# Second LayerNorm of a per-image mixer: order of the rounds on four engines

## The edit

VectorE does the inverse and the product of block t-1 in round t, behind the sum of the same block, in place of block t-2; from round 4 a key-value sum stands between them. ScalarE's `x3` copy stands ahead of the square of its round and no longer behind the root, and its key-value work comes one round sooner. TensorE's transposes and key-value products come one round sooner, so that its loop has 11 rounds in place of 12, and VectorE's 8 in place of 9. No instruction is added or taken away.

```diff
@@ -1055,21 +1055,21 @@
                     mm.then_inc(kv_acc, 1)


-                for t in range(NT // 4 + 5):
+                for t in range(NT // 4 + 4):
                     if t < NT // 4:
                         rows_back(t)
                     if 2 <= t < NT // 4 + 2:
                         image_rows(t - 2)
-                    if t >= 5:
-                        g = t - 5
+                    if t >= 4:
+                        g = t - 4
                         pe.wait_ge(ln2_out, groups_done + g + 1)
                         pe.wait_ge(ones_out, groups_done + g + 1)
                         for s in range(4):
                             mm = pe.transpose(ps[:, g, s * T2:(s + 1) * T2], tk_tile[0:T2, 4 * g + s, :],
                                               eye[0:T2, 0:T2])
                         mm.then_inc(x3_mm, 1)
-                    if t >= 6:
-                        kv(t - 6)
+                    if t >= 5:
+                        kv(t - 5)

                 for t in range(KV_AHEAD, KV_JOBS + KV_LAG):
                     if t < KV_JOBS:
@@ -1266,11 +1266,18 @@
                         .then_inc(kv_stdd, 1)


+                def x3_copy(g):
+
+                    act.wait_ge(x3_mm, groups_done + g + 1)
+                    act.activation(x3[:, g * CH:(g + 1) * CH], bank(g, CH), ACT.Copy).then_inc(x3_out, 1)
+
                 for t in range(NT // 4 + 2):
                     if t in (1, 3, 4):
                         rows_copy({1: 4, 3: 5, 4: 6}[t])
-                    if t >= 6:
-                        kv_deviation(t - 6)
+                    if 5 <= t < NT // 4 + 1:
+                        kv_deviation(t - 5)
+                    if t >= 2:
+                        x3_copy(t - 2)
                     if t < NT // 4:
                         act.wait_ge(x2_out, groups_done + t + 1)
                         if t >= 2:
@@ -1279,13 +1286,9 @@
                     if 1 <= t <= NT // 4:
                         act.wait_ge(ln2_sum, groups_done + t)
                         deviations(act, t - 1, t, ln2_std)
-                    if t >= 2:
-                        g = t - 2
-                        act.wait_ge(x3_mm, groups_done + g + 1)
-                        act.activation(x3[:, g * CH:(g + 1) * CH], bank(g, CH), ACT.Copy).then_inc(x3_out, 1)
-                    if t >= 4:
-                        kv_square(t - 4)
-                        kv_copy(t - 4)
+                    if 3 <= t < NT // 4 + 1:
+                        kv_square(t - 3)
+                        kv_copy(t - 3)


                 for t in range(3, KV_JOBS):
@@ -1443,7 +1446,7 @@
                     norm_values(dve, t, v_dve)


-                for t in range(NT // 4 + 2):
+                for t in range(NT // 4 + 1):
                     if t < len(VT_DVE):
                         rows_copy(VT_DVE[t])
                     if t < NT // 4:
@@ -1454,8 +1457,10 @@
                         a = t - 1
                         dve.wait_ge(ln2_sq, groups_done + a + 1)
                         squares_sum(dve, a, sq[0:T2, a % 2, :], ln2_sum)
-                    if t >= 2:
-                        g = t - 2
+                    if t >= 4:
+                        kv_squares_sum(t - 4)
+                    if t >= 1:
+                        g = t - 1
                         dve.wait_ge(ln2_std, groups_done + g + 1)
                         inverses(dve, g, g + 1, ln2_rstd)
                         dve.wait_ge(ln2_rstd, groups_done + g + 1)
@@ -1465,9 +1470,7 @@
                             ln_rstd[0:T2, g * 8:(g + 1) * 8].unsqueeze(2).broadcast_to([T2, 8, C - 1]), ALU.mult)\
                            .then_inc(ln2_out, 1)
                     if t >= 5:
-                        kv_squares_sum(t - 5)
-                    if t >= 6:
-                        kv_inverse(t - 6)
+                        kv_inverse(t - 5)


                 for t in range(4, KV_JOBS + 2):
```

## The program it belongs to

```python
def _forward(x, ...):                      # after a depthwise 3x3 convolution; x is (images, 56, 56, 64), f32
    x = x + _afno(_ln(x, n1_g, n1_b), ...) # spectral mixing; ends with an inverse transform along the rows
    x = _ln(x, n2_g, n2_b)                 # the second LayerNorm: over the 64 channels of each pixel
    h = x.reshape(Bx, Hx * Wx, C)
    # _galerkin: q, k, v = linear(h); k and v are normalised over the 8 elements of each head,
    # kv = sum over tokens of k^T v, then q @ kv @ wo
    x = x + _galerkin(h, wq, bq, wk, bk, wv, bv, lnk_g, lnk_b, lnv_g, lnv_b, wo, bo)
    x = _ln(x, n3_g, n3_b)
    return x + gelu(x @ w_up.T + b_up) @ w_down.T + b_down
```

## Where the time went without the edit

| | before |
|---|---|
| time, median of 3 runs (lowest to highest) | 366.77 us (364.03 to 409.1) |
| the profiled execution: its time / span | 365.17 us / 363.4 us |
| TensorE busy | 335.6 us (92%) |
| VectorE busy | 241.8 us (67%) |
| ScalarE busy | 220.2 us (61%) |
| GpSimd busy | 90.9 us (25%) |
| chain that ended last, by engine | PE 76%, DVE 12%, ACT 5%, issue 2%, DMA 2% |
| spans of the 8 cores | 360.5 to 363.4 us |

### Its profile

The page is one execution under the profiler, slowest core; times in us unless marked ns, Lnnn a source line. Parts: engine busy times, 40 slices in busy tenths (PEclk is TensorE's granted clock), DMA queues, the critical chain, the costliest instruction groups (busy, mean ns, idle before and its releaser), DMA issues.

```text
span 363.4 us, 6963 instructions; the slowest of 8 cores (360.5 to 363.4 us)
## 1 busy us (share of the span) xinstructions
PE 335.6 (92%) x2702; PEld 206.7 (57%) x2702; DVE 241.8 (67%) x442; ACT 220.2 (61%) x451; POOL 90.9 (25%) x105
## 2 busy tenths in 40 slices
PE   0999999999988998999989999999997998999994
PEld 0579952248656885434553993237865887444431
DVE  4978568875798958998455457885589776912111
ACT  1179447860489949656365647772168967775660
POOL 2325999400005811334300000000002660110000
PEclk9999999999999999999999999999998999999998
DMA  7831061000000000001010034000000000000111
GB/s 157 272 123 60 14 146 28 0 2 2 0 2 1 4 0 2 0 0 78 0 51 27 17 89 106 2 2 2 2 0 1 3 0 2 0 0 2 77 51 52
DMA packets 4896, 12.48 MB, mean 34 GB/s; under 512 B 896, under 2 KB 3712, under 8 KB 4608
## 3 DMA queue, kind: packets, MB, share of 16 engines
q1 hardware_dynamic: 4864, 12.04, 11.5%
HBM read 5.50 MB, written 3.21 MB: 24 GB/s over the span
## 4 chain that ended last, share of the span: by engine, by line
PE 76%; DVE 12%; ACT 5%; issue 2%; DMA 2%; SPq 0%; DVEq 0%
PE ps L1125 10%; PE ps L1139 10%; PE ps L942 8%; PE ps L957 7%; PE ps L1037 5%; PE ps L1053 4%; PE ps L925 4%; PE ps L1004 3%; PE ps L527 3%; PE ps L1016 3%; PE ps L1044 2%; DMA xin<-in_x_dram 2%; PE ps L1026 2%; DVE tk L1462 2%; PE ps L873 2%
## 5 line engine op out<-in xcount | busy, mean ns | idle before, releaser
L1331 ACT ACTIVATE big<-ps,up_b 128x448 f32<-128x448 f32 x112 | 61.1, 648 | 36.5 <-PE ps L1125 36.4
L1125 PE MATMUL ps<-u_sb,up_w 64*128 64x448 f32 x224 | 50.0, 559 | 2.5 <-ACT u_sb L1311 2.1
L1139 PE MATMUL ps<-big,kept_w 128*64 128x448 f32 x224 | 45.9, 547 | 0.0
L1374 DVE TENSOR_SCALAR big<-ps,kept_w 128x392 f32<-128x392 f32 (+1 forms) x64 | 37.9, 635 | 10.4 <-PE ps L942 9.7
L1209 ACT ACTIVATE big<-ps,kept_w 128x392 f32<-128x392 f32 (+1 forms) x64 | 34.9, 596 | 16.1 <-PE ps L942 14.5
L1624 POOL TENSOR_SCALAR ostage<-u_sb,second_w,y_b 128x448 f32<-128x448 f32 x14 | 18.8, 1343 | 80.5 <-DVE u_sb L1534 57.0
L1125 PEld LDWEIGHTS ps<-u_sb,up_w 64*128 64x128 f32 x224 | 21.1, 186 | 29.0 <-issue 18.6
L1604 POOL MEMSET tk<- 112x8 f32 x14 | 1.6, 113 | 132.1 <-PE ps L1026 132.1
L942 PE MATMUL ps<-parts,l_w 32*128 32x392 f32 (+1 forms) x256 | 33.9, 550 | 0.2 <-DVE big L1374 0.2
L456 DVE SCALAR_TENSOR_TENSOR x<-xin,first_w,x 128x440 f32<-128x440 f32 (+8 forms) x21 | 30.1, 1432 | 0.5
L1037 PE MATMUL ps<-kv_w,flat 128*112 128x256 f32 x112 | 29.6, 390 | 0.0
(11 more groups left out here) (155 smaller groups left out, 625.5 us busy)
## 6 DMA issues: line engine op xcount, KB each, us to landing
parts<-parts SPq DMA_DIRECT2D x24, 98.0 KB, 2.2
xin<-in_x_dram SPq DMA_DIRECT2D x1, 1568.0 KB, 9.1
big<-in_prep_dram SPq DMA_DIRECT2D x1, 1345.0 KB, 13.0
out_dram<-ostage SPq DMA_DIRECT2D x2, 672.0 KB, 3.0
xin<-in_x_dram SPq DMA_DIRECT2D x1, 896.0 KB, 7.5
parts<-parts SPq DMA_DIRECT2D x8, 112.0 KB, 2.3
out_dram<-ostage SPq DMA_DIRECT2D x2, 448.0 KB, 2.5
out_dram<-ostage SPq DMA_DIRECT2D x4, 224.0 KB, 3.0
```

The lines of the kernel that those rows point to most:

```text
L1125: pe.matmul(bank(banks[job], CH), up_w[rows, u * P:(u + 1) * P], u_sb[rows, c % U_SLOTS, :], start=True, stop=True).then_inc(up_mm, 1)
L1139: mm = pe.matmul(ps[b * C:(b + 1) * C, down_banks[c], 0:CH], wt["w_down"][:, u * C:(u + 1) * C], m_hid[:, c % 2, 2 * u + b, :], start=(u = ...
L1331: act.activation(m_hid[:, c % 2, j, :], bank(banks[job], CH), ACT.Gelu, bias=up_b[:, j // 2:j // 2 + 1]).then_inc(gelu_out, 1)
L1374: dve.tensor_scalar(f_hid[:, step % 2, c, 0:cols], bank(job % 6, cols), wt["b_l1"][:, CHUNK_OF[c]:CHUNK_OF[c] + 1], 0.0, ALU.add, ALU.max)\
```

## Forecast, written ahead of the run

VectorE was taken to set the pace in the second LayerNorm's stage, with ScalarE full behind it. About 2.3 us of added idle time a pair, 4.6 for both, on 365.2 gave 369.8 us, range 364.8 to 374.3 us.

## On the chip

Change in run time: +2.0%.

| | before | after |
|---|---|---|
| time, median (lowest to highest) | 365.81 us (364.03 to 409.1, 4 runs) | 372.51 us (371.12 to 373.78, 4 runs) |
| ratio, 95% interval | | 1.0199 [1.013, 1.0268] |
| span of the profiled execution | 363.4 us | 371.3 us |
| spans of its 8 cores | 360.5 to 363.4 us | 366.6 to 371.3 us |
| busy: TensorE, VectorE, ScalarE | 335.6, 241.8, 220.2 us | 338.7, 240.5, 221.9 us |

The kernel became slower by 6.7 us by these medians; the interval of the ratio reaches to both sides of 2%. Now and then an execution is some 12% longer, with a lower clock on the cores of one die; the 409.1 us above (without it the median before is 364.86 us) and one of 417.09 us in the last experiment are such, and the medians count them while the ratios leave them out. The slowest core is core 6 in the trace before and core 0 in the trace after.

A forecast was written before the change was run, and what follows sets the result against it.

The forecast's parts named there:

- VectorE sets the pace, and at most a microsecond a pair can be won: Second LayerNorm's stage: VectorE busy 3.93 of 4 us, TensorE 3.10; winnable is VectorE's idle time, about a microsecond a pair.
- A later end of the stage moves everything after it: Behind the second LayerNorm's stage: ScalarE is full, 11.93 of 12 us, so a later stage end delays all that follows.
- The change closes a loop of 2.9 us within one round: Product, transposes, x3 copy, square, root, inverse, next product: 2.9 us against rounds of 2.3; before, hidden over more rounds.
- Rounds 1 to 3 idle 0.6 to 0.9 us each, round 4 a little, rounds 5 to 7 cover the loop; 2.3 us a pair: VectorE's idle time for the root: rounds without key-value sum wait, later ones cover it; about 2.3 us added a pair.
- the term for the stage: Idle time added in the second LayerNorm's stage: about 2.3 us a pair, 4.6 us for both.
- With gaps on TensorE its clock may fall: Added TensorE gaps lower its clock in both pairs: some 3 us more per pair, 376 us; slower by over 2%, chance 0.14.
- The other way out: VectorE's wait for the root nearly hidden by early square and transposes: about 364.5 us; within 2% had chance 0.84 overall.

The follow-up runs named there:

- the last experiment: The kernel before with only VectorE's inverse and product moved to block t-1 in round t; 371.15 us, ratio 1.0117.

## Afterwards

### Why the prediction was right, and where its sum fell short

The forecast was 369.8 us (364.8 to 374.3), slower within 2%; measured were 372.51 us against 365.81. The direction and the main mechanism came out as forecast. That it stayed within 2% is luck as much as foresight: the ratio is 1.0199, and its interval, 1.013 to 1.0268, reaches past 2%.

Two stretches are used below. The stage runs from VectorE's first add (of the residual, in PSUM) to the start of its last product with the inverse root; the longer stretch runs on to the end of TensorE's last key-value product. A core is undisturbed where TensorE's clock did not fall in the stretch.

**The main cause.** The kernel got slower because VectorE, by taking the product of a block in the round in which that block's squares are summed, has to wait for ScalarE's root of the sum it has just made. It waited for no root before and for 2.6 us of roots a pair after, and the stage went from 18.41 to 21.35 us. With the product alone moved, in the kernel before, the stage took 20.03 us with seven waits for the root (0.90 us, then 0.37 each), the longer stretch 38.0 us in place of 36.2, and the kernel 371.15 us against 366.07. The rest comes from what was moved with it, above all the x3 copy, which put ahead of the square lengthens the way to the root: the later waits are 0.76 us with it there and 0.37 with it behind the root. The four combinations of x3 copy and TensorE's loop, with product and key-value work a round sooner in all of them, undisturbed cores:

| stage, us (18.41 before) | x3 copy behind the root | x3 copy ahead of the square |
|---|---|---|
| TensorE in 12 rounds | 19.79 | 21.15 |
| TensorE in 11 rounds | 20.70 | 21.35 (the change) |

From the corner at top left, which is 1.38 us above the kernel before, the copy alone adds 1.36 us, TensorE's order (transposes and key-value products a round sooner) alone 0.91, and both together 1.56, over half of the 2.94 us.

**VectorE sets the pace, and at most a microsecond a pair can be won.** It held: VectorE's idle time in the stage before was 1.2 us, in four waits for TensorE, and the change won 0.4 us of it.

**A later end of the stage moves everything after it.** It held: from the last product to the end of the last key-value product undisturbed cores take 17.8 us before and after.

**The change closes a loop of 2.9 us within one round.** It held: 2.86 us from product to product of blocks 0 and 1, with the same members and almost the same times that the rows of before gave (0.70 us from the end of the product to the start of the copy before, 0.69 after).

**Rounds 1 to 3 idle 0.6 to 0.9 us each, round 4 a little, rounds 5 to 7 cover the loop; 2.3 us a pair.** As idle time this was nearly right: VectorE waited 0.90, 0.76 and 0.76 us for roots in rounds 1 to 3, not at all in round 4 and 0.16 us in round 5, 2.58 us in all, and as it waited 0.44 us less for TensorE, its idle time grew by 2.14 us a pair. But the stage grew by 2.94 us. The sum stood on VectorE's work in it being the same, and it was not: with the product a round sooner and the key-value sum ahead of it, four key-value sums stand ahead of the last product in place of three. One takes 0.59 us; the last 0.2 us were not traced to an instruction. The sums stand where VectorE would otherwise wait: with the product alone moved and no sum ahead of it, the waits for roots went on to the last round, 3.1 us in all. So the term for the stage was too small by 0.6 us a pair, 1.2 us in all.

**With gaps on TensorE its clock may fall.** This was priced as the way to a time over 2% slower and put at nothing in the sum, and that step failed. The fall came, in half of the stretches (8 of 16). In the changed kernel the stretch from the first add to the last key-value product takes 39.11 us on a core with full clock and up to 42.13 on one without (37.28 at most before), and the slowest core sets the time. With matmuls that compute nothing in the gaps, all cores took 39.11 to 39.14 us and the kernel 370.17 us, 2.3 less. So of the 6.7 us, 5.8 are the two stages at 2.9 us. The other 0.9 us is a difference and was not measured by itself; it fits a fall that costs the slowest core more than the one that the kernel before had already (about 1 us). The forecast lay 2.7 us under the measured time: 1.2 us are the term for the stage, 0.9 us the clock, and 0.6 us that it started from 365.2 us, where the kernel before has a median of 365.81.

The other way out, a level time with the wait for the root nearly hidden because the square could start while the add ended, didn't happen: with the copy ahead of it the square of block 2 started 0.54 us after the end of its add, against 0.04 us before.

### What to carry to other kernels

When the loops of several engines are staggered, a round of lag is what hides the way there and back; taking it out pays only where the other engine's answer (here a wait of 0.4 to 0.9 us behind the sum) is shorter than what else stands in the round. Before moving a step, write the loop that it closes as a list, with durations from the trace and through every engine, and compare it with the round. Then write down which other work the move puts ahead of the stage's last step: here one key-value sum more, 0.59 us. And check each new order against the loops of the other engines: two trials that put VectorE's product back to block t-2, one with TensorE's shorter loop and one with only the key-value work still a round sooner, had turns of up to 8 us and of 3.7 us, where 2.3 had been the norm. On TensorE price the gaps twice: as waits, and as the clock behind them.

### What the runs showed of the hardware

The granted clock fell without a pause of over 1.58 us. In the stage of the changed kernel, core 0, TensorE's idle times were 1.46, 0.53, 0.69, 0.54, 1.58 and 0.95 us, and it was busy for 2.25 of the 4 us from 108 to 112. At 115 us the clock had fallen: eight key-value matmuls took 3.62 us, where eight took 1.89 us before the change, about twice as long. The granted clock from 116 to 120 us is 0.50, which is the lower of the two levels of 1.2 and 2.4 GHz. The kernel before, core 6:

```profile
112.93 1.89 PE L1037 MATMUL ps<-kv_w,flat 128*112 128x256 f32 x8
```

and the changed one, core 0:

```profile
115.59 3.62 PE L1037 MATMUL ps<-kv_w,flat 128*112 128x256 f32 x8
```

The Trainium skill, page "Perfetto Trace Analysis", section "Matmul Optimizations", says that TensorE scales its power with its use, so that matmuls should come back to back; ten matmuls a pair put into TensorE's waits, which took the fall away on all eight cores, agree with that.

Nor is the fall the same on all cores: in the first pair cores 0, 2, 4 and 6 of the changed kernel have stages alike to 0.01 us (21.35 and 21.36), and behind them cores 2 and 6 show no fall while cores 0 and 4 lose 3.0 us. Nor do TensorE's idle times tell them apart: on core 6 they are the same six, 1.11 us sooner, and from 112 to 124 us it kept the full clock where core 0 had 0.72 (window in us; PE, PEld, DVE, ACT, POOL busy with instructions; clock; DMA share; GB/s):

```profile
112.00:124.00 12.00, 11.05 (x67) 9.40 (x66) 10.09 (x22) 11.08 (x27) 7.65 (x14) 1.00 0.01 2
```

What decides between them was not tried.
